# Weight conversions issued after the seventh attention tile instead of at the program's start

## The edit

The conversions are no longer emitted ahead of everything else in GpSimd's program; they are emitted in the first loop, between `a1_tile(7)` and `a2_chunk(6)`, and the first of them waits for the v copy of tile 6.

```diff
-    def emit_weight_conversions():
+    def emit_weight_conversions(after=()):
         tok = None
         for e in range(NE):
             tok = kb.op("G", lambda gp, e=e: gp.dma_start(
-                out=d_wec[e, :, :], in_=d_wexp[e, :, :]), inc=chCv[0], k=16)
+                out=d_wec[e, :, :], in_=d_wexp[e, :, :]),
+                after=after if e == 0 else (), inc=chCv[0], k=16)
         tok = kb.op("G", lambda gp: gp.dma_start(out=d_wshc, in_=d_wsh),
                     inc=chCv[0], k=16)
         return (tok,)
 
-    tok_wcache = emit_weight_conversions()
+    tok_wcache = None
...
     for i in range(NT + 1):
         if i < NT:
             a1_tile(i)
+        if i == 7:
+            tok_wcache = emit_weight_conversions(after=(tok_vt[6],))
         if i >= 1:
             a2_chunk(i - 1)
```

## The computation

```python
# per batch element: x is (4096, 1024) f32
x = x + layernorm(attn(layernorm(x), W_q, W_k, W_v, W_o))
x = x + layernorm(ffn(layernorm(x), gate_w, We1, be1, We3, be3, We2, be2, Ws1, bs1, Ws3, bs3, Ws2, bs2))

# attn: q = elu(x W_q)+1, k = elu(x W_k)+1, v = x W_v   (64 columns each)
# S_t = S_{t-1} + k_t v_t^T ; z_t = z_{t-1} + k_t       (causal linear attention)
# o_t = (S_t q_t) / max(z_t . q_t, 1e-6) ; out = o W_o

# ffn: softmax gate over 16 experts, top 2 weights per row
# for each expert e in order:
#   s = silu(x We1^T + be1) * (x We3^T + be3)            (511 columns)
#   h = concat(sqrt(sum(s^2)+1), s) ; out = h We2^T + be2, with its own "time" column
#   y = where(hit, lorentz_normalise(y + w_e * out), y)
# then the same once with the shared weights (1023 columns)
```

## The kernel as it stood

| what | value |
|---|---|
| time, median of 2 runs | 7663.95 us (7583.8 and 7744.1) |
| time of the profiled execution | 7532.84 us |
| its span on core 3, the slowest | 7531.2 us |
| spans of the other cores | 7503.3 to 7522.5 us |
| PE busy | 4634.5 us (62%) |
| DVE busy | 3662.1 us (49%) |
| ACT busy | 3459.5 us (46%) |
| software queue | 61.58 MB, 7.6% of 16 engines' span |
| hardware queue | 357.44 MB, 14.9% |
| granted TensorE clock, mean of core 3 | 0.783 |

### Its profile

One profiled execution on the slowest core, in us unless ns is written; L12 is line 12 of the kernel. 1 busy time (PEld: TensorE's weight loads), 2 busy tenths in 40 slices (PEclk: granted clock), 3 DMA queues, 4 the chain that ended last, 5 costly groups with the idle time before them and its releaser, 6 DMA issues.

```text
span 7531.2 us, 86149 instructions; the slowest of 8 cores (7503.3 to 7531.2 us)
## 1 busy us (share of the span) xinstructions
PE 4634.5 (62%) x27904; PEld 2816.0 (37%) x27904; DVE 3662.1 (49%) x8672; ACT 3459.5 (46%) x6173; POOL 42.1 (1%) x39
## 2 busy tenths in 40 slices
PE   0003332324777877788778672877788778877772
PEld 0002222224434544454445341544454445444441
DVE  0003344444555555555555434555555555555534
ACT  0002223222566556655565433556555565566534
POOL 0000000000000000000000000000000000000000
PEclk9996555556888888888778886887888888887886
DMA  9991111113112111211111103111211121111102
GB/s 108 109 105 43 34 37 59 58 59 94 41 41 67 53 44 41 65 53 47 41 62 35 55 12 134 55 41 41 68 55 41 41 68 53 44 41 44 61 17 87
DMA packets 355250, 424.53 MB, mean 56 GB/s; under 512 B 46306, under 2 KB 325602, under 8 KB 348658
## 3 DMA queue, kind: packets, MB, share of 16 engines
q1 hardware_dynamic: 349714, 357.44, 14.9%
q0 software_dynamic: 5088, 61.58, 7.6%
HBM read 438.62 MB, written 103.00 MB: 72 GB/s over the span
## 4 chain that ended last, share of the span: by engine, by line
ACT 32%; PE 31%; DVE 16%; issue 9%; another core or an unknown queue 8%; DMA 2%; DVEq 1%; ACTq 1%; SPq 0%
ACT s_sqs L1013 8%; ACT s_sqs L1038 8%; ACT s_y L1071 8%; PE psA L880 5%; PE psB L880 5%; PE psB L891 5%; PE psA L891 4%; PE p_s1C L880 2%; DMA s_x<-x2sp 2%; DVE s_c L1061 2%; DVE s_c L334 2%; ACT s_c L1052 2%; PE p_gate L734 2%; PE p_s3C L891 1%
## 5 line engine op out<-in xcount | busy, mean ns | idle before, releaser
L985 PE MATMUL psB<-s_we,s_sf 128*128 128x512 bf16 (+1 forms) x2048 | 680.7, 491 | 312.5 <-DVE s_w L1026 312.5
L985 PE MATMUL psA<-s_we,s_sf 128*128 128x512 bf16 (+1 forms) x2048 | 690.2, 497 | 279.1 <-DVE s_w L1026 257.8
L1071 ACT ACTIVATE s_y<-s_w,s_c 128x1024 f32<-128x1024 f32 x544 | 625.6, 1150 | 356.2 <-DVE s_c L1061 353.1
L908 ACT ACTIVATE s_a<-s_s1f,s_beb 128x256 bf16<-128x256 f32 x1152 | 492.1, 497 | 537.7 <-DVE s_s1f L902 536.6
L880 PE MATMUL psA<-s_xtb,s_we 128*128 128x256 bf16 x4096 | 550.5, 301 | 229.9 <-DMA s_xtb<-xtsp 165.6
L929 ACT ACTIVATE s_sq<-s_sf 128x1024 bf16<-128x1024 bf16 (+1 forms) x272 | 301.2, 1108 | 760.5 <-DVE s_sf L924 743.4
L891 PE MATMUL psA<-s_xtb,s_we 128*128 128x256 bf16 x4096 | 540.1, 297 | 164.1 <-DVE s_w L1026 164.1
L1013 ACT ACTIVATE s_sqs<-s_b 128x1023 bf16<-128x1023 bf16 x544 | 576.2, 1059 | 98.8 <-DVE s_b L1010 97.7
L1038 ACT ACTIVATE s_sqs<-s_w 128x1023 bf16<-128x1023 f32 x544 | 567.3, 1043 | 0.5
L880 PEld LDWEIGHTS psA<-s_xtb,s_we 128*128 128x128 bf16 x4096 | 431.0, 108 | 359.9 <-issue 275.1
L891 PEld LDWEIGHTS psA<-s_xtb,s_we 128*128 128x128 bf16 x4096 | 434.3, 107 | 253.9 <-issue 171.7
(11 more groups left out here) (169 smaller groups left out, 6475.9 us busy)
## 6 DMA issues: line engine op xcount, KB each, us to landing
s_xtb<-xtsp SPq DMA_DIRECT2D x272, 512.0 KB, 3.9
s_we<-wec SPq DMA_DIRECT2D x32, 3326.8 KB, 12.0
wec<-wexp POOLq DMA_DIRECT2D x16, 3326.8 KB, 268.5
s_x<-x SPq DMA_DIRECT2D x64, 512.0 KB, 4.1
x2sp<-s_x SPq DMA_DIRECT2D x32, 512.0 KB, 2.6
s_x<-x2sp SPq DMA_DIRECT2D x32, 512.0 KB, 4.2
out<-s_x SPq DMA_DIRECT2D x32, 512.0 KB, 2.9
s_we<-wshc SPq DMA_DIRECT2D x2, 6397.8 KB, 19.2
```

The costliest lines, as they stand in the source:

```text
L908: s.activation(out=s_a[:, it * GRP:(it + 1) * GRP], in_=s_s1f[:, (it - it0) * GRP:(it - it0 + 1) * GRP], func=AF.Silu, bias=bsl[:, it:it + ...
L985: wnh=wnh, pob=pob: t.matmul(pob(nh * 512, nh * 512 + wnh), s_sf[:, sfo + kt * GRP + tt * 128: sfo + kt * GRP + tt * 128 + 128], wsl[:, w2 ...
L1071: s.activation(out=ysl, in_=zsl, func=AF.Identity, scale=rcol),
```

## A guess before measuring

The start was bound by x loads waiting for constants queued behind the weight conversions, then the first loop by packet turns between queues. 7533 - 562 + 270 = 7241, say 7250 us, with 8 in 10 between 7000 and 7340.

## Measured

New time over old: 0.9639, so faster.

| | kernel before | changed kernel |
|---|---|---|
| median of all executions | 7663.59 us (10 executions, 7534.84 to 7818.07) | 7378.16 us (11 executions, 7256.91 to 7535.24) |
| profiled execution | 7532.84 us | 7254.47 us |
| span of the slowest core | 7531.2 us | 7252.9 us |

The ratio is 0.9639, 95% interval 0.9566 to 0.9713: the change makes the kernel 3.6% faster. In many executions of either kernel one die (cores 0 to 3, or 4 to 7), sometimes both, runs at a lower granted clock and takes up to 4% longer, which is in the medians and is left out of the ratio and of the comparisons of stages that follow.

What follows compares the result with a forecast made beforehand.

Steps and rivals of the forecast that it cites:

- The wait at the start goes: Before the first x tile: with the conversions behind tile 6, the tile starts at about 20 us, not 582.1, freeing 562 us.
- The conversions slow the first loop by turns: First loop: queues alternate packets, so the tile period is 34 instead of 15.6 us for 15 tiles, giving back 270 us.
- The shared weights and the second loop cost nothing: Shared weights follow the experts in small packets beside the last tiles, ending before the stage that stores; no loss was added.
- The sum: Whole kernel: 7533 us less 562 freed plus 270 given back is 7241, say 7250 us; 8 in 10 between 7000 and 7340.
- The strongest case for no gain: x loads starve wholly while the queue converts, moving 565 us to the middle: 7533 us or little more; no own chance.
- Sharing by bytes: Queues beside the first loop share by bytes, which would hide the loads: about 6980 us; no chance of its own given.

## Looking back

### Why the time fell by 3.6%, and why the forecast of 7250 us missed the median

**The cause.** Before, the loads of four small attention weights, for which the first x loads wait, stood in the software queue behind all 17 weight conversions, and the first tile began at 582.1 us; after, it begins at 15.3 us, which is 566.8 us gained. With the conversions put back at the start of the program, but behind those four loads, the kernel took 7278.66 us, where one with the conversions ahead of them took about 7521 us on the same chip: the order of the constants is what gains, and the place after tile 6 adds little. Of the gain 293.9 us are given back in the first loop, because each transfer engine takes packets of the two queues in turn, and a conversion's packet, 26.7 KB on average, makes a turn last 4.11 us. With the same conversions cut into packets of 13.3 KB the first loop took 540.4 us, with 3.3 KB 501.3 us, and with the whole packets 794.3 us; undisturbed it takes 500.4 us.

The Trainium skill, in "DMA: Bandwidth & Descriptors", section "Queues, rings and completion order", says that each engine round-robins between the queues that have work, a whole packet at a time. By that rule the trace agrees: 1169 packets of one queue against 1167 of the other in 300 us. The same sentence gives a packet as typically 9 to 17 descriptors, by which the share of an x load on one engine, 9 packets in this trace, would pass in one turn of about 4 us; a load came every 37.1 us, which is nine turns, so a turn here is a single row of 4 KB, and the measurement decides. The same page, section "SWDGE vs HWDGE vs iDMA", puts a packet at preferably no more than 4096 bytes; here those of the conversions hold 31.18 MB / 1169 = 26.7 KB on average and 30.4 KB at most, and cutting them to 3.3 KB removed the loss in the first loop.

**The wait at the start goes, worth 562 us.** Right: 566.8 us; the first tile was there at 15.3 us, where about 20 had been estimated.

**The conversions slow the first loop by turns, giving back 270 us.** Right in its mechanism, 24 us too small in size: the first loop lost 293.9 us. The prediction gave an x load 8 packets per engine and 34 us, and 15 tiles 18 us more each. In the 300 us that were counted, the hardware queue moved 1167 packets for 4.21 MB, which is 8.0 loads of 512 KB and so 9.1 packets per engine for each; at 4.11 us a pair that is 37.4 us, and the tiles came every 37.1 us. Over the whole stretch 14 tiles took 36.5 us each, 20.9 more than alone, 293 us together. The Trainium skill has in "DMA: Bandwidth & Descriptors", section "Why a DMA increments its semaphore by 16 and not by 1", that each engine ends its share with a write to the semaphore. The trace agrees with a ninth packet: in the kernel before, 27 x loads that had the queues to themselves made 3888 packets, 144 each, and 16 of these 144, one for each engine, were under 512 bytes.

**The shared weights and the second loop cost nothing.** Right: beside the shared weights, whose packets hold 2.6 KB, the tiles came every 15.6 us, and the second loop took 705.3 us against 705.7.

**The sum, 7533 - 562 + 270 = 7241, said as 7250 us, in a range of 7000 to 7340.** The difference was about right: forecast 292 us, measured 278.4 us between the two profiled executions (7532.84 and 7254.47 us). The medians differ by 285.4 us; that this is closer still is luck, as the executions behind each of them spread over some 280 us. The step that failed is the base of the sum, 7533 us. That is the profiled execution, quicker than all ten timed ones; the time to be forecast is the median of all, and the two timed runs of before, at 7583.8 and 7744.1 us, stood well above it. From the stated 7664 us the same difference gives 7372 us, and 7378.16 us were measured, outside the range. The upper bound was set by what the change might do and left out the spread that the kernel itself had shown.

**The strongest case for no gain, full starvation of the x loads at 7533 us.** It did not come about in the first loop, where a tile came through every 37.1 us. With the conversions moved beside the second loop, whose tiles have nine times the packets, something near it did: that loop took 1194.9 us instead of 705.7, so 489 of the 567 us gained were lost, and cores 0 to 3, granted the higher clock in that run, took about 7431 us. Sharing by bytes, at 6980 us, did not occur either: it would have hidden the loads, and with the bytes unchanged the loss followed the size of the packets, 294, 40 and 1 us in the first loop.

### What to carry to other kernels

Look first at what the slow start really waits for: here 512 KB of small weights stood in the same queue as 61 MB of work that nobody needed for another 1.8 ms, and issuing them first would have been enough. When a background transfer is to run beside loads that set the pace, count packets, not bytes: packets per tile and engine, times the length of the background's packet, must stay under the tile's period (nine turns of 1.96 us gave a period of 17.2 us where 15.6 are possible), so cut the background into short rows and put it beside the stage with the fewest packets. And forecast a median from the median, not from the one execution that was profiled.

### What was unexpected of the hardware

Cutting the conversions into pieces did not slow them much. From 200 to 500 us, with x loads beside them, the software queue moved 31.18 MB in packets of 26.7 KB on average, 29.58 MB in packets of 13.3 KB and 27.64 MB in packets of 3.3 KB; all queues together moved 118, 130 and 126 GB/s. The extra time of an x load beside packets of 3.3 KB is not in its turns: the load issued at 203.3 us had no packet under way from 203 to 209 us, and all its 144 packets from 209 to 216 us, so about half of the 13.7 us passed before the first of them. Alone, the load issued at 20.7 us in the changed kernel had its first packet 1.0 us later. What these first 6 us are is not shown.
